# A token tower with a mixture of experts on one core: head of the expert stage, row layout and index limits changed

### Which function is being tuned?

```python
h = tok(x)                      # codebook lookup and MLP
h = h + attn(layernorm(h))      # attention on 4 low bins, convolution on the others
h = h + ffn(layernorm(h))

# ffn: E, K, NG, TG = 64, 8, 8, 4; CAP = 256; SCALE = 2.5
scores = sigmoid(x @ gate_weight.T)
# 4 of 8 groups by their best two scores + e_bias, then the best 8 experts
topk_w = scores[topk_idx]
topk_w = topk_w / (topk_w.sum(-1) + 1e-20) * SCALE
# an expert takes its first CAP tokens, in token order; the others are dropped
xe = zeros((E, CAP, H)).at[sorted_e, pos].set(x[order // K], mode='drop')
ye = (silu(xe @ w1.T) * (xe @ w3.T)) @ w2.T
out = segment_sum(ye * weights, token) # back to the tokens
shared = (silu(x @ shared_gate.T) * (x @ shared_up.T)) @ shared_down.T
return out + shared
```

### Which lines change?

1. Rows in HBM go by partition first: token row `p * 64 + tile` in place of `tile * 128 + p`, in `token_rows` and `out_rows`. A step's store then has four neighbouring rows for each partition. The index of a token is `fine * 64 + tile`; an empty slot gives 8192, so the gather's index is cut to 8191. The host turns the result's rows back.
2. The three kinds of indirect DMA on GpSimd lose their `bounds_check`.
3. In the last routing step ScalarE copies the counts of the first six experts by themselves and signals them; the others' follow, and the copy to `base` is left out. The first `columns` waits only for the first copy.
4. The weights' scale of the last step moves from GpSimd (a power) to VectorE (a multiply and a reciprocal), ahead of the last results.
5. TensorE multiplies constants (128x512 results that nobody reads) after the last counting: one product ahead of the first `columns`, two after each of the next two.
6. The first sigmoid of the routing stage comes ahead of the last copy of attention values on ScalarE, and Silu's table load behind that copy.

```diff
@@ -127,7 +127,7 @@
     slot = np.broadcast_to(np.arange(CAP), (P, CAP))
     cols = np.zeros((P, 8))
     cols[:, 0], cols[:, 1] = row, row + P
-    cols[:, 2], cols[:, 3] = TRASH - P + row, TRASH + row
+    cols[:, 2], cols[:, 3] = TRASH - P * TILES + row, TRASH - P * TILES + P + row
     cols[:, 4], cols[:, 6] = -0.5, -1.0
     cols[:, 5] = row % TILES != 0
     f32 = np.concatenate([dft, idft_low.reshape(P, -1), mask, eye, cols], 1).astype(np.float32)
@@ -540,10 +540,11 @@
         out_stored = st.sems("out_stored0 out_stored1")
         (low_mm, h_ready, var_ready, rstd_ready, x_ready, turned, xT_ready, hi_ready, lo_ready, route_mm, scores_ready,
          chosen, counts_mm, counted, gate_mm, up_mm, silu_done, hidden_ready, down_mm, out_ready, weighted, rows_ready,
-         pow_done, weights_split, sigmoid_done, scores_turned) = st.sems(
+         pow_done, weights_split, sigmoid_done, scores_turned,
+         first_counted) = st.sems(
             "low_mm h_ready var_ready rstd_ready x_ready turned xT_ready hi_ready lo_ready route_mm scores_ready "
             "chosen counts_mm counted gate_mm up_mm silu_done hidden_ready down_mm out_ready weighted rows_ready "
-            "pow_done weights_split sigmoid_done scores_turned")
+            "pow_done weights_split sigmoid_done scores_turned first_counted")
         w_loaded = st.sems(" ".join(f"w_loaded{i}" for i in range(W_RING)))
         gathered = st.sems(" ".join(f"gathered{i}" for i in range(X_RING)))
         added = st.sems("added0 added1")
@@ -680,13 +681,13 @@
                 sp.dma_start(ew[e % W_RING], d["experts"][e, :, :]).then_inc(w_loaded[e % W_RING], 16)
 
             for s in range(STEPS):
-                rows = slice(s * QT * P, (s + 1) * QT * P)
+                tiles = slice(s * QT, (s + 1) * QT)
                 sp.wait_ge(rows_ready, s + 1)
                 sp.wait_ge(x_ready, s + 1)
-                sp.dma_start(k.token_rows[rows, :].rearrange("(t p) n -> p t n", p=P), x[s % ROUND][:, :, :]
+                sp.dma_start(k.token_rows[:, :].rearrange("(p t) n -> p t n", p=P)[:, tiles, :], x[s % ROUND][:, :, :]
                              ).then_inc(rows_stored[s % ROUND], 16)
                 sp.wait_ge(out_ready, s + 1)
-                sp.dma_start(out[rows, :].rearrange("(t p) n -> p t n", p=P), res[s % 2][:, :, :]
+                sp.dma_start(out[0:T, :].rearrange("(p t) n -> p t n", p=P)[:, tiles, :], res[s % 2][:, :, :]
                              ).then_inc(out_stored[s % 2], 16)
                 if s == STEPS - 3:
                     for e in range(W_RING):
@@ -702,8 +703,8 @@
                     pool.sem_inc(k.pool_waited, 1)
                 for t in range(2):
                     nc.gpsimd.indirect_dma_start(tokens[s % RING][:, t, :], None, k.table[:, :],
-                                                 bass.IndirectOffsetOnAxis(ap=k.idx[:, s * 2 + t:s * 2 + t + 1], axis=0),
-                                                 bounds_check=CODES - 1).then_inc(rows_gathered[s % RING], 16)
+                                                 bass.IndirectOffsetOnAxis(ap=k.idx[:, s * 2 + t:s * 2 + t + 1], axis=0)
+                                                 ).then_inc(rows_gathered[s % RING], 16)
 
             pool.wait_ge(k.trash_zeroed, 1)
             pool.dma_start(out[T:T + CAP, :].rearrange("(t p) n -> p t n", p=P),
@@ -737,7 +738,8 @@
             for s in range(STEPS):
                 if s + 2 < STEPS:
                     norm_factors(s + 2)
-                weight_scale(s, s % ROUND)
+                if s + 1 < STEPS:
+                    weight_scale(s, s % ROUND)
                 if s % ROUND == ROUND - 1:
                     ch.restart()
             for q in rows_stored:
@@ -754,8 +756,8 @@
                     pool.sem_inc(k.pool_waited, 1)
                 for hf in range(HALVES):
                     nc.gpsimd.indirect_dma_start(ex[s % X_RING][:, hf, :], None, k.token_rows[:, :],
-                                                 bass.IndirectOffsetOnAxis(ap=k.gather_idx[:, s, hf:hf + 1], axis=0),
-                                                 bounds_check=T - 1).then_inc(gathered[s % X_RING], 16)
+                                                 bass.IndirectOffsetOnAxis(ap=k.gather_idx[:, s, hf:hf + 1], axis=0)
+                                                 ).then_inc(gathered[s % X_RING], 16)
 
             def add(s):
                 pool.wait_ge(scaled, s + 1)
@@ -765,7 +767,7 @@
                     pool.sem_inc(k.pool_waited, 1)
                 for hf in range(HALVES):
                     nc.gpsimd.indirect_dma_start(out[:, :], bass.IndirectOffsetOnAxis(ap=k.scatter_idx[:, s, hf:hf + 1], axis=0),
-                                                 ey[s % Y_RING][:, hf, :], None, bounds_check=T + CAP - 1, compute_op=ALU.add
+                                                 ey[s % Y_RING][:, hf, :], None, compute_op=ALU.add
                                                  ).then_inc(added[s % 2], 16)
 
             for s in range(AHEAD):
@@ -1041,6 +1043,9 @@
                 need(pe, columns_copied, q - 1)
                 if q == 0:
                     pe.wait_ge(scores_ready, STEPS)
+                    pe.wait_ge(counted, STEPS - 1)
+                    pe.wait_ge(first_counted, 1)
+                if q == LEAD:
                     pe.wait_ge(counted, STEPS)
                 now = k.counts[:, q * P + 1:(q + 1) * P + 1]
                 last = k.counts[:, q * P:(q + 1) * P]
@@ -1063,6 +1068,12 @@
                         mm = nc.tensor.matmul(pick_ps[:, e, CAP + hf:CAP + hf + 1], one, k.tile_col[rows, :],
                                               start=True, stop=True)
                 mm.then_inc(picked, 1)
+
+            def keep_warm(n):
+
+                need(pe, hidden_ready, 2 * STEPS - 1)
+                for _ in range(n):
+                    nc.tensor.matmul(up_ps[:, :], k.ident, k.idft_low[:, 0:4, :].rearrange("p v t -> p (v t)"), start=True, stop=True)
 
             def e_turn(s):
                 if s >= E:
@@ -1170,9 +1181,13 @@
                     up(s + 1, nxt, 0)
                 down_product(s, par, (2, 3))
                 count(s)
+            keep_warm(1)
+            columns(0)
             for q in range(LEAD):
-                columns(q)
                 pick(q)
+                if q + 1 < LEAD:
+                    columns(q + 1)
+                    keep_warm(2)
             e_turn(0)
             expand(0)
             for s in range(E):
@@ -1304,6 +1319,8 @@
                 need(act, scores_turned, s - 1)
                 nc.scalar.activation(scores_T, route_ps[:, 0:QT // 2 * P], ACT.Sigmoid).then_inc(sigmoid_done, 1)
 
+            def load_silu():
+
                 nc.scalar.activation(silu_table, k.cols[:, 4:5], ACT.Silu)
 
             def scores_copy(s, par):
@@ -1320,9 +1337,14 @@
 
             def count_copy(s):
                 need(act, counts_mm, s)
-                nc.scalar.activation(base[:, :], count_ps[:, QE - E:QE], ACT.Copy)
                 to = k.counts[:, 1:1 + E * TILES].rearrange("p (e t) -> p t e", e=E)[:, s * QT:(s + 1) * QT, :]
-                nc.scalar.activation(to, count_ps[:, 0:QE].rearrange("p (t e) -> p t e", t=QT), ACT.Copy).then_inc(counted, 1)
+                frm = count_ps[:, 0:QE].rearrange("p (t e) -> p t e", t=QT)
+                if s + 1 < STEPS:
+                    nc.scalar.activation(base[:, :], count_ps[:, QE - E:QE], ACT.Copy)
+                    nc.scalar.activation(to, frm, ACT.Copy).then_inc(counted, 1)
+                else:
+                    nc.scalar.activation(to[:, :, 0:2 * LEAD], frm[:, :, 0:2 * LEAD], ACT.Copy).then_inc(first_counted, 1)
+                    nc.scalar.activation(to[:, :, 2 * LEAD:], frm[:, :, 2 * LEAD:], ACT.Copy).then_inc(counted, 1)
 
             def column_copies(q):
                 act.wait_ge(columns_mm, q + 1)
@@ -1405,8 +1427,9 @@
                     turn_copy(0, 0, which=(0,))
                     probs_copy(g)
                     turn_copy(0, 0, which=(1,))
+                    score(0)
                     values_copy(g)
-            score(0)
+            load_silu()
             scores_copy(0, 0)
             silu_fn(0, 0)
             normalise(1)
@@ -1642,7 +1666,12 @@
                 w = x[c][:, :, D:D + E]
                 ch.link(tt(w, by_tile(scores[par][:, :]), by_tile(sel), ALU.mult))
                 need(dve, rows_ready, s - 1)
-                nc.vector.tensor_reduce(wsum, w, AX, ALU.add).then_inc(weighted, 1)
+                if s + 1 < STEPS:
+                    nc.vector.tensor_reduce(wsum, w, AX, ALU.add).then_inc(weighted, 1)
+                else:
+                    ch.link(nc.vector.tensor_reduce(wsum, w, AX, ALU.add))
+                    ch.link(nc.vector.tensor_scalar(wsum, wsum, 1e-20, 1.0 / SCALE, ALU.add, ALU.mult))
+                    nc.vector.reciprocal(x[c][:, :, D + E], wsum).then_inc(rows_ready, 1)
 
             def find_tile(q):
```

(8 more changed lines are left out.)

### Where does the old version spend its time?

How to read it: one execution, slowest core, us unless ns; L and a number is a source line. 1 busy time by engine, 2 the same in 40 slices (tenths; PEclk the granted TensorE clock), 3 DMA queues, 4 the chain that set the end, 5 groups by cost and what they waited for, 6 DMA issues and landing times.

```text
span 1094.1 us, 16573 instructions
## 1 busy us (share of the span) xinstructions
PE 885.5 (81%) x5102; PEld 675.4 (62%) x5102; DVE 661.2 (60%) x2184; ACT 515.8 (47%) x1282; POOL 530.2 (48%) x459
## 2 busy tenths in 40 slices
PE   8995689999999998999999958667566776666571
PEld 6985556666668875777777746455455555454450
DVE  6885589999768887799999983223222222222300
ACT  4221467667555666677777733233233333333320
POOL 1222846676000001122222237888787887778883
PEclk9998599999999999999999988888888878888986
DMA  6111453333000000122223347777776777777762
GB/s 226 58 58 58 124 198 97 97 97 97 20 1 11 1 1 1 44 89 88 88 93 111 103 167 145 148 153 158 144 148 146 148 148 156 139 158 141 156 120 34
DMA packets 65378, 114.10 MB, mean 104 GB/s; under 512 B 8272, under 2 KB 45008, under 8 KB 65296
## 3 DMA queue, kind: packets, MB, share of 16 engines
q0 software_dynamic: 29776, 55.07, 27.1%
q1 hardware_dynamic: 35520, 58.03, 15.7%
HBM read 72.84 MB, written 40.24 MB: 103 GB/s over the span
## 4 chain that ended last, share of the span: by engine, by line
PE 41%; issue 19%; POOL 18%; ACT 4%; DMA 4%; DVE 4%; POOLq 1%; ACTq 0%; DVEq 0%
POOL out_rows L767 9%; POOL z L756 8%; PE m_ps_B L1008 8%; PE m_ps_A L1019 5%; PE m_ps_B L835 4%; PE m_ps_A L794 3%; PE m_ps_A L864 2%; PE m_ps_A L945 2%; PE m_ps_B L845 2%; PE m_ps_B L846 2%; DMA z<-token_rows,gather_idx 2%; PE m_ps_A L958 1%; PE m_ps_A L821 1%; DMA out_rows<-z,scatter_idx 1%; PE m_ps_B L981 1%
## 5 line engine op out<-in xcount | busy, mean ns | idle before, releaser
L767 POOL DMA_INDIRECT out_rows<-z,scatter_idx x128 | 204.7, 1600 | 56.4 <-issue 45.5
L1690 DVE TENSOR_TENSOR z<-m_ps_B,z 128x256 f32<-128x256 f32 x64 | 27.2, 424 | 291.8 <-PE m_ps_B L1091 289.3
L1076 PE MATMUL m_ps_A<-const,z 128*128 128x128 f32 x256 | 50.2, 328 | 135.7 <-DMA z<-token_rows,gather_idx 135.7
L756 POOL DMA_INDIRECT z<-token_rows,gather_idx x128 | 137.3, 1072 | 43.4 <-issue 38.5
L1091 PE MATMUL m_ps_B<-z 128*128 128x256 f32 x512 | 155.4, 457 | 0.7 <-ACT z L1342 0.7
L1459 DVE SCALAR_TENSOR_TENSOR m_arena<-m_arena,bw_dw 128x232 f32<-128x232 f32 x384 | 144.9, 452 | 13.3 <-ACT m_arena L1210 13.3
L704 POOL DMA_INDIRECT m_arena<-code_table,idx x64 | 114.1, 1783 | 60.6 <-PE m_ps_B L846 41.4
L1091 PEld LDWEIGHTS m_ps_B<-z 128*128 128x128 f32 x512 | 119.9, 239 | 31.4 <-ACT z L1342 8.8
L1342 ACT ACTIVATE z<-m_ps_A 128x512 f32<-128x512 f32 x64 | 38.2, 597 | 202.9 <-PE m_ps_A L1076 202.9
L1076 PEld LDWEIGHTS m_ps_A<-const,z 128*128 128x128 f32 x256 | 32.4, 162 | 144.6 <-DMA z<-token_rows,gather_idx 144.2
L718 POOL TENSOR_SCALAR m_arena<-m_arena 128x4 f32<-128x4 f32 x16 | 3.9, 244 | 218.0 <-DVE m_arena L1544 218.0
(11 more groups left out here) (184 smaller groups left out, 1926.4 us busy)
## 6 DMA issues: line engine op xcount, KB each, us to landing
z<-in_experts SPq DMA_DIRECT2D x64, 384.0 KB, 4.0
token_rows<-m_arena SPq DMA_DIRECT2D x16, 648.0 KB, 3.5
out_rows<-m_arena SPq DMA_DIRECT2D x16, 512.0 KB, 4.5
code_table<-z SPq DMA_DIRECT2D x16, 256.0 KB, 2.0
z<-token_rows,gather_idx POOLq DMA_INDIRECT x128, 4.2
out_rows<-z,scatter_idx POOLq DMA_INDIRECT x128
z<-in_codes_T SPq DMA_DIRECT2D x3, 512.0 KB, 9.8
z<-in_tok_W SPq DMA_DIRECT2D x4, 256.0 KB, 4.8
```

The costliest lines, as they stand in the source:

```text
L756: nc.gpsimd.indirect_dma_start(ex[s % X_RING][:, hf, :], None, k.token_rows[:, :], bass.IndirectOffsetOnAxis(ap=k.gather_idx[:, s, hf:hf + ...
L767: nc.gpsimd.indirect_dma_start(out[:, :], bass.IndirectOffsetOnAxis(ap=k.scatter_idx[:, s, hf:hf + 1], axis=0), ey[s % Y_RING][:, hf, :], ...
L1076: mm = nc.tensor.transpose(ex_ps[s % 2][:, h * CAP + hf * P:h * CAP + (hf + 1) * P], ex[s % X_RING][:, hf, h * P:(h + 1) * P], k.ident)
```

### How fast was the old version?

| what | value |
|---|---|
| median of three runs | 1107.11 us |
| the profiled execution: its own time | 1095.84 us |
| its span | 1094.1 us |
| GpSimd (POOL) busy, 664 to 1094 us | 333.11 of 430 us, 248 instructions |
| TensorE (PE) busy, same stretch | 270.02 us, granted clock 0.83 |
| DMA share, same stretch | 0.71 |
| POOL gathers by `gather_idx` (L756) | x128, 137.3 us, 1072 ns each |
| POOL adds by `scatter_idx` (L767) | x128, 204.7 us, 1600 ns each |
| POOL gathers from the table (L704) | x64, 114.1 us, 1783 ns each |
| last copy of counts on ScalarE (L1325) | starts 643.32, 1.31 us |
| granted clock by 2 us, 642 to 664 us | 1.00 1.00 0.63 0.50 0.50 0.50 0.50 0.50 0.50 0.96 1.00 |

### Faster or slower?

The edit saved 0.74% of the run time.

The changed kernel took 1095.92 us in the median of seven runs (1092.42 to 1098.26); the kernel before, run beside it, took 1104.71 us (seven runs, 1099.40 to 1110.48). The ratio is 0.9926, with a 95% interval of 0.9897 to 0.9955: 8.2 us less, between 5.0 and 11.4.

A forecast was written before the change was run, and what follows sets the result against it. Routing was taken as bound by TensorE, the expert stage's head by a VectorE chain, the loop by GpSimd's order. 2.4 + 0.2 + 1.2 + 3, less about 1: near 6 us, so 1101 us; 8 in 10 between 1084 and 1111.

The forecast's parts named there:

- The sigmoid ahead of the values' copy: Start of routing, bound by TensorE: the 2.4 us wait before the scores' turn goes, and TensorE keeps the gain.
- The index path of the head: Head of the expert stage: counts come 1.1 us earlier, but VectorE stays busy until about 645.2 us; gain 0.2 us.
- The clock at the first expert: First expert's product, at half clock: even chance that constant products hold the clock, worth up to 2.4 us, so about 1.2.
- The loop: Expert loop on GpSimd: shorter gathers give nothing; adds without limits save 0.03 us each, 3 us in all.
- what the loop gives back: Expert loop: a deduction of about 1 us from the summed gains.
- Rows 64 KB apart: Result rows in the expert loop: adds might land 0.2 us later, 64 times, 13 us, giving 1114 us; slower had chance 0.15.

### Why was the prediction right, and where it was not?

The forecast was 1101 us from 1107.1, a gain of 6 us, 1084 to 1111, faster by over half a per cent at 0.52. Measured were 1095.92 us beside 1104.71, 0.74% less (0.45 to 1.03%). The direction and the range held. Of the 5 us between forecast and result, 2.4 lie in the time of before, which seven runs put lower than three. Of the steps, the one at the start of routing held as told; the one on the clock met its size by another course than the one told; the one on the loop failed.

**The main cause** is that two stages get going earlier. At the start of routing TensorE no longer waits 2.38 us for a sigmoid. At the start of the expert stage the first add comes 1.7 us earlier, for the greater part by the clock at the first expert's product (1.2 us on the mean). With the row layout and the index limits both put back, so that only the changes at these two starts were left, the kernel still took 1097.3 us beside 1104.5, ratio 0.9927 (0.9905 to 0.9950), as good as the whole change. To this the loop adds about 1.5 us by the traces.

- **The sigmoid ahead of the values' copy: 2.4 us, as forecast.** The step was that the scores' turn waits 2.38 us for copy, table load and sigmoid, and that TensorE sets the pace from there to the end of routing. From the last values' product of attention to the last counting product of routing, four traces with the early sigmoid show 209.0 to 209.2 us, and three without it 211.5 to 211.7. With it put back alone, a fourth showed 213.2: there the clock fell to half at the end of the wait, and twelve products behind it took 4.00 us in place of 2.76. So the wait costs 2.4 us and at times 4. The table load in it took 1.28 us. The Trainium skill, "ScalarE: Activation LUTs", section "What ACT_TABLE_LOAD costs", states about 1283 ns for the load, which the trace bears out, and 1380 ns more of draining at each switch, which this trace does not show, and the trace decides: the load started at 434.00 us, right behind the copy, and the sigmoid at 435.30.

- **The index path of the head: 0.2 us forecast, 0.3 to 0.4 measured.** The step was that earlier counts help little, since VectorE still has the last results to add. From the last counting to the first gather it was 7.01 us before and 6.61 after, and 6.72 with the constant products taken out. The lookup did start where the results ended. The first constant product took 1.02 us and not the 0.5 that were put on it; that cost nothing, since VectorE was still busy then.

- **The clock at the first expert: 1.2 us on the mean forecast and measured, in part by luck.** The step was an even chance that constant products hold the clock, worth up to 2.4 us. With them the first expert's product (eight matmuls) took 1.99, 1.99, 3.62 and 3.32 us in four traces; without them 3.78, 3.40, 3.44 and 3.54. The first add came 18.0, 18.1, 19.6 and 19.1 us after the last counting, and 19.9 us with only the products taken out: 0.3 to 1.9 us. But the clock held in none of the four; the products only moved the moment at which it falls. In two traces it fell about when the first pair of them began (granted clock 0.89 and 0.91 over 644 to 646 us, then 0.50; the pair took 3.61 and 3.66 us in place of 1.96) and was back before the expert's product; in two it fell when that product began or shortly after. The Trainium skill, "TensorE: Matmul & The Clock Gate", section "Part 1: The HAM clock gate", says that the number of slow matmuls varies from run to run of one kernel with the phase of the monitor. The four traces, which have the same products in this stretch and differ elsewhere, agree with that.

- **The loop: 3 us by shorter adds. Here the step failed.** The prediction said that shorter gathers give nothing, because an add waits 3.1 us for the last one to land anyway, and that adds without a limit would be 0.03 us shorter. (No row stood behind the 0.03 us, and over 128 adds they are 3.8 us and not 3; nor behind the 1 us that was taken off for what the loop gives back, which no run isolates.) It is the other way round: an add takes 1.62 or 1.57 us with and without limits, and a gather went from 1.05 or 1.10 to 0.98 or 1.02 us. And the time between an expert's last add and the next one's first did shrink: two shorter gathers with three gaps of 0.3 make 2.91 us in place of 3.06, and landing, which I had read as a fixed 3.1 us, spreads around that. With limits no such gap was under 3.05 us; without them a quarter to a half of the gaps were, which adds up to 1.1 to 2.4 us over the loop. Part of it may be earlier landing: where nothing but landing was waited for, it took 3.02 to 3.18 us in three traces with limits and 2.94 to 3.09 in five without. Which of the two limits, on the gather or on the add, is worth how much stays open.

- **Rows 64 KB apart: the danger named did not come.** With old rows but no limits the loop took 418.6 us and the kernel 1093.0 beside 1101.8, ratio 0.9928 against 0.9926 for the whole change. The new layout made 12,290 fewer packets, and neither helped nor hurt by anything these runs can show. In the loop, the median of that gap was 3.07 us in one trace with old rows and 3.09 to 3.12 in four with new ones, all without limits; a harm of 2 us can't be excluded.

**The sum.** From the traces: 2.4 us at the sigmoid, 1.7 from the last counting to the first add (mean 18.7 of the four with all of the head's changes, 20.4 of the three without), about 1.5 in the loop: 5.6 us. The timings say 8.2, between 5.0 and 11.4. What is above 5.6 stays open, and so is how the timings share it out: the two starts alone timed at 0.9927, the loop's part alone at 0.9956 (0.9932 to 0.9980), and together they would be more than the 0.9926 of the whole. Two things could fill a part of it: the fall of the clock at the sigmoid's wait, 1.6 us in one of four traces and so 0.4 on the mean, and a shift in the timings, since the kernel before timed against itself came out at 0.9979 (0.9956 to 1.0002), 2.2 us low. And the first profiled execution of before was a lucky one: a second took 1102.1 us of span against 1094.1, with the stages from the attention's end to the expert loop as long within 0.2 us, and 6.7 us more in the loop.

### What carries over to other kernels?

When an instruction waits behind another engine's unrelated copy and a table load, look at what it really needs: moving one sigmoid ahead of a copy paid 2.4 us at a place where TensorE sets the pace. Where two waits are about equal, here an issue order of 3.06 us and a landing of about 3.1, don't count a saving in the one as worth nothing: the other spreads, and each time it is short the first one sets the time. Before two profiles are compared by their spans, see where the profiled execution stands among the timed ones.

### What was not expected of the hardware?

- A limit on the indices costs GpSimd about 0.07 us for a gather of 128 rows (0.98 and 1.02 us in place of 1.05 and 1.10) and nothing measurable for an add of 128 rows to HBM (1.62 and 1.57 us in both).
- Landing of such adds, with nothing between them, took 2.94 to 3.18 us from the end of the instruction to the next one's start, at the kernel's end (sixteen waits in eight traces; 3.02 to 3.18 with limits on the indices, 2.94 to 3.09 without). The Trainium skill, "DMA: Bandwidth & Descriptors", section "Anatomy of one DMA — SWDGE (gpsimd) path", puts the fixed cost of a DMA at about 2.0 us and most of it down to the receipt of the write. The traces show a longer time for these adds, measured over more than that; whether the receipt is what takes it no run here shows.
- In the loop 2 to 10 of 59 gaps between an expert's last add and the next one's first are over 3.5 us in each trace, and what they are over adds up to between 0.3 and 7.2 us, with no order by variant (0.8 and 5.2 us in two executions of one kernel). The loop took 417.8 to 427.0 us in the eight traces, the stretch from attention's end to the first add 227.1 to 232.3.
